# Short blocks between the stages: merged constants, priming on five queues, maxima by TensorE transpose, shared weight preparation

**Profiler page.** How to read it: one execution, slowest core, us unless ns; L and a number is a source line. 1 busy time by engine, 2 the same in 40 slices (tenths; PEclk the granted TensorE clock), 3 DMA queues, 4 the chain that set the end, 5 groups by cost and what they waited for, 6 DMA issues and landing times. The chain is left out here.

```text
span 4103.6 us, 88631 instructions
## 1 busy us (share of the span) xinstructions
PE 3543.8 (86%) x30914; PEld 3043.6 (74%) x30924; DVE 2519.7 (61%) x6705; ACT 2711.9 (66%) x6936; POOL 1581.3 (39%) x1911
## 2 busy tenths in 40 slices
PE   5889888888888847649999999999999985977989
PEld 4777777777777743338888888888888865977989
DVE  4665666566666538855655555556555545679766
ACT  4777777777777737626666666666666652478667
POOL 2666666666666632103333333333333330000000
PEclk8999999999999978979999999999999997999999
DMA  2010001001001012330010000000100003432333
GB/s 71 14 40 28 27 30 38 27 27 40 27 27 40 17 40 67 120 124 14 30 37 27 27 27 27 27 27 31 36 27 27 22 22 139 157 103 83 119 110 117
DMA packets 178715, 209.35 MB, mean 51 GB/s; under 512 B 13154, under 2 KB 151138, under 8 KB 178275
## 3 DMA queue, kind: packets, MB, share of 16 engines
q1 hardware_dynamic: 178274, 203.68, 15.4%
HBM read 133.37 MB, written 70.25 MB: 50 GB/s over the span
## 5 line engine op out<-in xcount | busy, mean ns | idle before, releaser
L1111 POOL TENSOR_TENSOR a_probs<-a_exps,a_inv_sums 128x512 f32<-128x512 f32 x512 | 535.5, 1046 | 803.0 <-DVE a_inv_sums L1084 798.5
L679 POOL TENSOR_TENSOR a_probs<-a_exps,a_inv_sums 128x512 f32<-128x512 f32 x512 | 532.2, 1040 | 437.9 <-DVE a_inv_sums L642 405.3
L989 ACT ACTIVATE a_exps<-a_ps_scores,a_minus_max 128x256 f32<-128x256 f32 x1024 | 480.1, 479 | 181.8 <-DVE a_minus_max L1067 181.8
L536 ACT ACTIVATE a_exps<-a_scores_masked,a_minus_max 128x256 f32<-128x256 f32 x1024 | 515.2, 508 | 115.4 <-DVE a_minus_max L623 114.1
L975 ACT COPY a_pT<-a_ps_pT 128x512 f32<-128x512 f32 x512 | 301.8, 589 | 291.7 <-PE a_ps_pT L930 287.1
L623 DVE CUSTOM_DVE_ANT_0 a_scores_masked<-a_ps_scores,a_minus_mask 128x256 f32<-128x256 f32 x1024 | 389.2, 417 | 104.0 <-PE a_ps_scores L411 73.2
L530 ACT COPY a_pT<-a_ps_pT 128x512 f32<-128x512 f32 x512 | 297.6, 581 | 187.1 <-PE a_ps_pT L446 186.8
L446 PE MATMUL a_ps_pT<-c_ident,a_probs 128*128 128x128 f32 x2048 | 332.5, 286 | 67.9 <-POOL a_probs L679 67.8
L930 PE MATMUL a_ps_pT<-c_ident,a_probs 128*128 128x128 f32 x2048 | 323.1, 280 | 34.8 <-ACT a_pT L975 34.7
L1067 DVE TENSOR_REDUCE a_minus_max<-a_ps_scores 128x2 f32<-128x512 f32 x512 | 344.0, 676 | 4.3 <-PE a_ps_scores L895 3.0
L446 PEld LDWEIGHTS a_ps_pT<-c_ident,a_probs 128*128 128x128 f32 x2048 | 226.1, 143 | 142.3 <-POOL a_probs L679 89.2
(11 more groups left out here) (333 smaller groups left out, 12254.4 us busy)
## 6 DMA issues: line engine op xcount, KB each, us to landing
a_ctx<-in_ctx SPq DMA_DIRECT2D x64, 256.0 KB, 3.2
x<-a_x_new SPq DMA_DIRECT2D x64, 256.0 KB, 2.1
xn<-a_xn_new SPq DMA_DIRECT2D x64, 256.0 KB, 2.1
f1u_xT_hi<-xT_dram SPq DMA_DIRECT2D x64, 256.0 KB, 2.6
f1u_xT_lo<-xT_dram SPq DMA_DIRECT2D x64, 256.0 KB, 2.9
a_x<-in_x SPq DMA_DIRECT2D x32, 256.0 KB, 3.7
a_x_res<-in_x SPq DMA_DIRECT2D x32, 256.0 KB, 3.0
f0u_xn<-xn SPq DMA_DIRECT2D x16, 512.0 KB, 3.8
```

The source lines that it names most:

```text
L536: nc.scalar.activation(exps[:, s % EB, qt, :], scores_masked[:, s % MB, qt, :], ACT.Exp, bias=minus_max[:, s % SB, qt:qt + 1], scale=-1.0, ...
L679: nc.gpsimd.tensor_tensor(probs[:, r % PB], exps[:, r % EB], inv_sums[:, r % SB, :].unsqueeze(2).broadcast_to([P, TT, S]), ALU.mult).then_ ...
L989: nc.scalar.activation(exps[:, s % EB, qt, :], ps_scores[s % SC][:, qt, :], ACT.Exp, bias=minus_max[:, s % SB, qt:qt + 1], scale=1.0, accu ...
L1111: nc.gpsimd.tensor_tensor(probs[:, r % PB], exps[:, r % EB], inv_sums[:, r % SB, :].unsqueeze(2).broadcast_to([P, TT, S]), ALU.mult).then_ ...
```

**Old kernel.**

| what | value |
|---|---|
| profiled execution's own time, and its span | 4105.4 us, 4103.6 us |
| TensorE busy, share of the span | 3543.8 us, 86% |
| VectorE, ScalarE, GpSimd busy | 2519.7 us (61%), 2711.9 us (66%), 1581.3 us (39%) |
| mean granted TensorE clock | 0.962 of full speed |
| last VectorE work of the first weight block ends | 28.2 us |
| the masked attention's maximum is complete; the sigmoid of the first global scale ends | 1515.2 us, 1520.7 us |
| the first feed-forward's weights: whole tiles cleared, first load issued, last result | 1525.8 to 1530.3 us, 1530.4 us, 1557.0 us |
| second global scale: its sigmoid ends, its GpSimd reduce ends | 1685.7 us, 1689.5 us |
| wide attention: weight halves done, first context load issued, first mean and variance ready | 1794.0 us, 1800.0 us, 1804.6 us |
| second feed-forward's weights: loads issued from, first inverse scales ready, last low half done, next block's load issued | 3384.8 us, 3392.7 us, 3423.7 us, 3431.5 us |
| gate maximum of the second feed-forward ready | 3601.9 us |

**Task.**

```python
x = x + tanh(g_xattn[0]) * L0_xattn(layernorm(x), ctx, ...)   # 16 heads of 16
x = x + tanh(g_ffn[0])   * L0_ffn(layernorm(x), ...)          # hidden 704
x = x + tanh(g_xattn[1]) * L1_xattn(layernorm(x), ctx, ...)   # 16 heads of 64
x = x + tanh(g_ffn[1])   * L1_ffn(layernorm(x), ...)          # hidden 768

def _act_fake_quant(x, clip_factor):          # L0_ffn: one scale for the whole tensor
    scale = sigmoid(clip_factor) * max(abs(x)) / 127
    return clip(round(x / scale), -128, 127) * scale
def act_qdq(x):                               # L1_ffn: before, between and behind the products
    scale = maximum(max(abs(x)) / 32767, 1e-12)
    return clip(round(x / scale), -32768, 32767) * scale
def lpbq_dequant(w):                          # L1_ffn weights: one scale for each 32 inputs
    s = maximum(max(abs(wb), axis=-1) / 7, 1e-12)
    return clip(round(wb / s), -8, 7) * s
```

**Patch.** The constants block is gone, and its work stands in the first weight block, where the high halves are made by ScalarE and the order of loads and of VectorE's work is another. `prime` spreads the increments over five engines. `global_scale` and the second feed-forward's weight block take the maximum over partitions by a TensorE transpose of the broadcast column and a VectorE reduce, in place of GpSimd's `partition_all_reduce`. In the first feed-forward's weight block only the padding is cleared, the loads wait for nothing, each weight has a semaphore of its own, and ScalarE widens the integers. In the second feed-forward's weight block the order of weights is up, down, gate in place of gate, up, down. The calls of `global_scale` pass `ident`, and the first attention is given the gates' inputs.

```diff
@@ -52,8 +52,9 @@
         return self.primed[-1]
 
     def prime(self):
-        for sem in self.primed:
-            self.nc.sync.sem_inc(sem, 1)
+        engines = (self.nc.sync, self.nc.scalar, self.nc.vector, self.nc.gpsimd, self.nc.tensor)
+        for k, sem in enumerate(self.primed):
+            engines[k % len(engines)].sem_inc(sem, 1)
         self.nc.all_engine_barrier()
...
@@ -191,6 +166,8 @@
             dst = {"Wq": wq, "Wk": wk, "Wv": wv, "Wo": wo, "W1": w1, "W2": w2}
             stage = {n: ti.sb("stage_" + n, [P, FT, D] if n == "W2" else [P, DT, FF] if n == "W1" else [P, DT, D]) for n in names}
             stage_b1, b1_lo = ti.sb("stage_b1", [P, FF]), ti.sb("b1_lo", [P, FF], F32R)
+            gate_raw = ti.sb("gate_raw", [P, 4])
+            zeroed, ident_done, gate_loaded = ti.sem("zeroed"), ti.sem("ident_done"), ti.sem("gate_loaded")
             loaded = {n: ti.sem("loaded_" + n) for n in names}
             (rows_loaded, mask_loaded, b1_loaded, b1_zeroed, b1_hi_ready, b1_lo_ready, b1_lo_placed, hi_ready, scaled) = (
                 ti.sem(x) for x in ("rows_loaded", "mask_loaded", "b1_loaded", "b1_zeroed", "b1_hi_ready", "b1_lo_ready",
@@ -199,10 +176,16 @@
 
                 @block.sync
                 def _(sp):
-                    for n in names:
+                    def load(n):
                         sp.dma_start(stage[n][:], w[n].rearrange("(k p) n -> p k n", p=P)).then_inc(loaded[n], 16)
+
+                    load("Wq")
                     sp.dma_start(stage_b1[0:1, :], w["b1"].unsqueeze(0)).then_inc(b1_loaded, 16)
                     sp.dma_start(minus_mask[:], w["mask"].rearrange("a b (t p) k -> p (a b t) k", p=P)).then_inc(mask_loaded, 16)
+                    for n in names[1:]:
+                        load(n)
+                    sp.dma_start(gate_raw[:, 0:2], g_xattn.partition_broadcast(P)).then_inc(gate_loaded, 16)
+                    sp.dma_start(gate_raw[:, 2:4], g_ffn.partition_broadcast(P)).then_inc(gate_loaded, 16)
                     for n in rows:
                         sp.dma_start(rows[n][:], w[n].partition_broadcast(P)).then_inc(rows_loaded, 16)
                     sp.wait_ge(b1_lo_ready, 1)
@@ -212,22 +195,31 @@
 
                 @block.gpsimd
                 def _(pool):
+                    nc.gpsimd.memset(ident[:], 0.0).then_inc(zeroed, 1)
+                    nc.gpsimd.memset(eps_tile[:], EPS)
+                    nc.gpsimd.memset(minus_half[:], -0.5)
+                    nc.gpsimd.memset(all_absmax[:], 0.0)
                     nc.gpsimd.memset(raw(b1_rows[:]), 0.0).then_inc(b1_zeroed, 1)
                     nc.gpsimd.memset(raw(ones[:]), 1.0)
                     nc.gpsimd.memset(v[:], 0.0)
+                    pool.wait_ge(zeroed, 1)
+                    nc.gpsimd.affine_select(out=ident[:], in_=ident[:], compare_op=ALU.not_equal, fill=1.0, base=0,
+                                            pattern=[[-1, P]], channel_multiplier=1).then_inc(ident_done, 1)
+
+                @block.scalar
+                def _(act):
+                    act.wait_ge(scaled, 1)
+                    for n, name in enumerate(names):
+                        act.wait_ge(loaded[name], 16)
+                        nc.scalar.copy(dst[name][0][:], stage[name][:]).then_inc(hi_ready, 1)
+                    act.wait_ge(gate_loaded, 32)
+
+                    nc.scalar.activation(gates[:], gate_raw[:], ACT.Tanh)
 
                 @block.vector
                 def _(dve):
-                    nc.vector.tensor_reduce(own_half[:], ident[:].rearrange("p (r a d) -> p a r d", r=ROWS, a=2), axis=AX.XY,
-                                            op=ALU.add)
                     dve.wait_ge(loaded["Wq"], 16)
                     nc.vector.tensor_scalar(stage["Wq"][:], stage["Wq"][:], -DH ** -0.5, None, ALU.mult).then_inc(scaled, 1)
-                    dve.wait_ge(scaled, 1)
-                    for n, name in enumerate(names):
-                        dve.wait_ge(loaded[name], 16)
-                        nc.vector.tensor_copy(dst[name][0][:], stage[name][:]).then_inc(hi_ready, 1)
-                        dve.wait_ge(hi_ready, n + 1)
-                        nc.vector.tensor_tensor(dst[name][1][:], stage[name][:], raw(dst[name][0][:]), ALU.subtract)
                     dve.wait_ge(b1_loaded, 16)
                     dve.wait_ge(b1_zeroed, 1)
                     nc.vector.tensor_copy(b1_rows[0:1, :], stage_b1[0:1, :]).then_inc(b1_hi_ready, 1)
@@ -235,6 +227,12 @@
                     nc.vector.tensor_tensor(b1_lo[0:1, :], stage_b1[0:1, :], raw(b1_rows[0:1, :]), ALU.subtract).then_inc(b1_lo_ready, 1)
                     dve.wait_ge(mask_loaded, 16)
                     nc.vector.tensor_scalar(minus_mask[:], minus_mask[:], -1.0, None, ALU.mult)
+                    for n, name in enumerate(names):
+                        dve.wait_ge(hi_ready, n + 1)
+                        nc.vector.tensor_tensor(dst[name][1][:], stage[name][:], raw(dst[name][0][:]), ALU.subtract)
+                    dve.wait_ge(ident_done, 1)
+                    nc.vector.tensor_reduce(own_half[:], ident[:].rearrange("p (r a d) -> p a r d", r=ROWS, a=2), axis=AX.XY,
+                                            op=ALU.add)
 
...
@@ -1133,18 +1130,19 @@
     return link
 
 
-def global_scale(nc, prefix, absmax_col, qmax, scale, inverse, clip=None, least=1e-12):
+def global_scale(nc, prefix, absmax_col, qmax, scale, inverse, ident, clip=None, least=1e-12):
 
     with ExitStack() as ctx:
         t = Tiles(nc, ctx, prefix)
         everywhere = t.sb("everywhere", [P, 1])
         clip_raw, clip_sigmoid = t.sb("clip_raw", [P, 1]), t.sb("clip_sigmoid", [P, 1])
-        reduced, clip_loaded, clip_done, chain = (t.sem(x) for x in ("reduced", "clip_loaded", "clip_done", "chain"))
+        ps_row = t.ps("ps_row", [P, P])
+        spread, clip_loaded, clip_done, chain = (t.sem(x) for x in ("spread", "clip_loaded", "clip_done", "chain"))
         with nc.Block() as block:
 
-            @block.gpsimd
-            def _(pool):
-                nc.gpsimd.partition_all_reduce(everywhere[:], absmax_col, P, RMAX).then_inc(reduced, 1)
+            @block.tensor
+            def _(pe):
+                nc.tensor.transpose(ps_row[:], absmax_col.broadcast_to([P, P]), ident[:]).then_inc(spread, 1)
 
             if clip is not None:
                 @block.sync
@@ -1159,7 +1157,8 @@
             @block.vector
             def _(dve):
                 link = linker(dve, chain)
-                dve.wait_ge(reduced, 1)
+                dve.wait_ge(spread, 1)
+                link(nc.vector.tensor_reduce(everywhere[:], ps_row[:], axis=AX.X, op=ALU.max))
                 if clip is not None:
                     dve.wait_ge(clip_done, 1)
...
@@ -1201,28 +1200,29 @@
             diag = ti.sb("diag", [P, DT, P])
             ps = [ti.ps(f"ps{i}", [P, 8, P], BF16) for i in range(2)]
             ps_row = ti.ps("ps_row", [P, DT, P])
-            zeroed, loaded, chain, diag_done, full, row_full, evacuated, ready = (ti.sem(x) for x in (
-                "zeroed", "loaded", "chain", "diag_done", "full", "row_full", "evacuated", "ready"))
+            loaded = {n: ti.sem("loaded_" + n) for n in stage}
+            chain, diag_done, full, row_full, evacuated, ints_done, ready = (ti.sem(x) for x in (
+                "chain", "diag_done", "full", "row_full", "evacuated", "ints_done", "ready"))
             with nc.Block() as block:
 
                 @block.sync
                 def _(sp):
-                    sp.wait_ge(zeroed, 3)
                     for n in ("gate", "up"):
                         sp.dma_start(stage[n][:, 0:IT - 1, :],
-                                     w[n][0:(IT - 1) * P, :].rearrange("(t p) h -> p t h", p=P)).then_inc(loaded, 16)
-                        sp.dma_start(stage[n][0:REST, IT - 1, :], w[n][(IT - 1) * P:I, :]).then_inc(loaded, 16)
-                    sp.dma_start(stage["down"][:, :, 0:I], w["down"].rearrange("(t p) i -> p t i", p=P)).then_inc(loaded, 16)
+                                     w[n][0:(IT - 1) * P, :].rearrange("(t p) h -> p t h", p=P)).then_inc(loaded[n], 16)
+                        sp.dma_start(stage[n][0:REST, IT - 1, :], w[n][(IT - 1) * P:I, :]).then_inc(loaded[n], 16)
+                    sp.dma_start(stage["down"][:, :, 0:I], w["down"].rearrange("(t p) i -> p t i", p=P)).then_inc(loaded["down"], 16)
 
                 @block.vector
                 def _(dve):
                     link = linker(dve, chain)
-                    for n in stage:
-                        nc.vector.memset(stage[n][:], 0.0).then_inc(zeroed, 1)
+                    for n in ("gate", "up"):
+                        nc.vector.memset(stage[n][REST:P, IT - 1, :], 0.0)
+                    nc.vector.memset(stage["down"][:, :, I:IT * P], 0.0)
                     nc.vector.memset(ones[:], 1.0)
                     link(nc.vector.tensor_copy(ident_bf[:], ident[:]))
-                    dve.wait_ge(loaded, 16 * 5)
```

(47 more changed lines are left out.)

**Outcome.** Faster: a run takes 1.1% less time than it did.

The changed kernel took 4061.05 us (median of 4, 4053.79 to 4064.81) against 4106.96 us before: ratio 0.9887, 95% interval 0.9875 to 0.9899, or 45.9 us less. The forecast was 4054 us. The profiled execution itself took 4053.79 us, span 4052.0, granted clock 0.967.

What follows compares the result with a forecast made beforehand. TensorE was taken to bound the long loops, which the change leaves alone, with the gain coming from short blocks between them. The terms summed to -52.3 us, so 4054 us, range 4042 to 4068.

Steps and rivals of the forecast that it cites:

- a block's idle time comes off the end one for one: Short blocks between the long loops: TensorE stands still there, so what a block loses leaves the end; sum -52.3 us.
- GpSimd's late operations are code fetched again because of the reduce: Second attention: GpSimd's first operation starts 4.2 us after its input, read as code fetched again after the reduce: -4.2 us.
- the merging: Start of the kernel: merged, loads start near 0.7 us and the first context load comes near 22 us: -14.5 us.
- The two scales that wait for a sigmoid: First feed-forward: the reduce ends after the sigmoid was ready; -3.4 us, and likewise -3.7 us before the down product.
- the weight block of the 8-bit feed-forward: First feed-forward: loads without the wait for cleared tiles, separate waits and widening on ScalarE: -9.5 us.
- Priming on five queues: Start and second attention: about 93 increments spread over five queues; priming in the second attention -4 us.
- The order of the weights: Second feed-forward's weight block: GpSimd's late first scaling gives -9.3 us; the reordering hides little, low halves coming late.
- The warm scales: Three warm reduces took only 0.35 us; transpose plus VectorE reduce costs more there: +1.3 us together.
- the way to no gain: Granted clock falling from 0.962 to about 0.95 over TensorE's work returns 45 us, near 4100; not faster: 0.03 plus 0.01.
- the contention in the weight blocks: Weight blocks: contention of GpSimd with VectorE could cost several us; no chance of its own given.

**Why the prediction was right, and where its terms were off.**

The main cause, stated outright: the change removed waits from short serial blocks in which TensorE stands still, and about half of them belong to one thing, GpSimd's `partition_all_reduce`. With only the reduces replaced by TensorE transposes the kernel took 4078.5 us instead of 4107.0; with all other parts of the change and the GpSimd reduces kept it took 4078.5 as well; with all of it 4056.9 in the same set. So the transposes are worth 28.5 us by themselves and 21.6 us on top of the rest. The other parts (the merged constants, the priming, the 8-bit weights, the order of the 4-bit weights) were not run apart from each other; what each is worth is read from its block in the traces. In the profile of the changed kernel no loop is shorter than before by more than 0.7 us.

**That a block's idle time comes off the end one for one.** Right. The short blocks lost 54.1 us in the profile, the span 51.6, and the loops' own durations stayed within 0.7 us except one. That the 51.6 us came so near the forecast gain of 52.3 is in part luck: the blocks gave 1.8 us more than forecast, and the loop that got longer took 2.7 us of it back.

**That GpSimd's late operations are code fetched again because of the reduce.** Right as to the reduce, and the strongest of the steps; the fetch itself is not shown. In the kernel before, a reduce of 0.38 us in the second feed-forward's weight block stood at 3394.5 us, and the scaling behind it began at 3401.65 after 6.74 us of "issue". In the kernel with the transposes alone the scaling began 0.1 us after its input, the block was 7.9 us shorter, and the wide attention's first GpSimd operation 4.1 us less late. That it follows from the reduce is shown both ways, since with the reduces kept both operations were late again, by "issue". In the kernel before, an instruction that configures GpSimd stands in front of both, by source line (durations in ns, first and last start in us):

```profile
L1100 POOLq MODIFY_POOL_CONFIG  x2: 11/11/11, 1800.1 to 1800.1; - x2
...
L1532 POOLq MODIFY_POOL_CONFIG  x2: 83/83/83, 3394.9 to 3394.9; - x2
```

The first was reached when the stage began, over 100 us after the last reduce, and its operation started 8.8 us later, 4.2 us after its input was ready; the second stands right behind its reduce. With transposes in place of the reduces neither is in the program. That the time is a fetch of code stays argued: the rows call it only "issue", and no DMA packet shows in the trace from 3394.95 to 3401.6 us. The Trainium skill says in "GPSIMD Engine Reference", section 2.1 (Instruction dispatch), that the first call after a library is loaded pays about 6 us with no visible profile instruction; the 6.74 and 6.96 us here (6.96 with the reduces kept) are near that. The same section can't be read as a price of every such load: with no reduce left in the program, the identity's operation began at 1.17 us, right behind the instruction that configures GpSimd, at 1.1.

**What was missed: the same price at the very start.** The prediction put the whole start into the merging (-14.5; -14.9 measured). But with the transposes alone the untouched constants block ended 4.7 us sooner, since the identity no longer waited 7.36 us. Merging hides that wait, the transposes remove it, and the two gains don't add: 5.9 and 13.9 us apart, 14.9 together.

**The two scales that wait for a sigmoid, and the weight block of the 8-bit feed-forward.** Forecast -3.4 and -3.7 for the scales, and both came so. The weights gave -10.9 in place of -9.5. From the finished scale to the first load it took 0.7 us instead of 5.7, since the loads no longer wait for cleared tiles; from there to VectorE's first result 4.0 us less, since it waited 3.6 us for the first weight in place of 8.6 for the last; and what follows in the block took 1.9 us less.

**Priming on five queues.** Forecast -4 in the wide attention, measured -2.6. The gap from the last weight half to the first context load fell from 6.0 to 3.5 us. The term was 1.4 us too large, and the 3.5 us that stay were not taken apart.

**The order of the weights.** The 16-bit feed-forward's weight block was forecast at -9.3 for GpSimd alone, with a new order of weights that hides little. The block gave -10.3: 7.9 by the transposes alone in the old order, and 2.4 more with the new order (2.8 by the new order while GpSimd was still late). The sum was near, its split was not.

**The warm scales.** Three later scales, whose GpSimd reduce did not wait for "issue", were forecast to lose 1.3 us together, and did: a transpose of 0.45 us and a VectorE reduce of 0.29 us with the steps between them, against 0.35 us on GpSimd where it does not wait for "issue".

**The shortfall.** The forecast gain was 52.3 us, the medians gave 45.9 and 50.1. The term that the sum did not have is what the loops give back. One pass of the second feed-forward was 2.7 us longer, by 3.2 us in five more waits of TensorE for late loads and 1.0 us of TensorE's own busy time, less the 1.5 us by which its first matmul came sooner. From its first matmul to its maximum that pass took 150.6 to 151.6 us in the three profiles without GpSimd reduces, and 146.2 and 147.5 in the two with them; that is a pattern in five profiles and not a proof. The cause stays open. The rest goes with the granted clock of the single executions: of the eight of the changed kernel the three at 0.967 took 4053.8 to 4055.0 us, the three at 0.965 took 4058.8 to 4062.3, and those at 0.964 and 0.963 took 4062.1 and 4064.8. In the kernel with the transposes alone no such order was seen, so it is a reading and not a proof. The fall of the clock below its old 0.962, named as the way to no gain, did not come.

**What to carry to other kernels.**

Look at the first operation of an engine after a rare one, not only at the rare one itself: a GpSimd reduce of 0.38 us cost its wait, and then 4 to 7 us more at the next ordinary GpSimd operation on the path, 119 us later in one case. A maximum over partitions by transpose and VectorE reduce costs under 1 us and leaves GpSimd alone; it lost here, by 0.4 us, only where the reduce was warm, that is, where GpSimd's operation before it was a reduce as well. Where two parts of a change remove the same wait, as at the start here, their gains apart add up to more than the whole.

**What the runs showed of the hardware that was not expected.**

The wait of the identity's operation at the start of the program depends on operations that come 1500 us later: 7.36 us in the kernel before, 10.98 in the merged block with the reduces kept, none in either kernel without them, though an instruction that configures GpSimd stands before it in all four. That instruction, by source line, in the kernel before (durations in ns, first and last start in us):

```profile
L94 POOLq MODIFY_POOL_CONFIG  x2: 11/11/11, 1.1 to 1.2; - x2
```

and in the kernel with the transposes alone, where the identity followed at 1.17 us instead of 8.39:

```profile
L94 POOLq MODIFY_POOL_CONFIG  x2: 11/11/11, 1.1 to 1.1; - x2
```

In both programs that wait here, the last GpSimd operation is such a reduce, at 3950.15 us in the kernel before. GpSimd still set up for it when the next execution starts would fit that; no run here tests it.

VectorE waits for GpSimd where the two overlap. In the second feed-forward's weight block the rescaling of 1536 integers per partition took 4.20 us while GpSimd worked, in the changed kernel, and 1.76 right after (timeline, VectorE and two operations of GpSimd):

```profile
3353.30 2.77 POOL L1537 TENSOR_TENSOR f1w_stage_up<-f1w_stage_up,f1w_inv 128x1536 f32<-128x1536 f32 x1 [12.18 <-DVE f1w_inv L1547]
3354.86 1.25 DVE L1546 TENSOR_SCALAR f1w_scale<-f1w_scale 128x48 f32<-128x48 f32 x1
...
3360.07 3.36 POOL L1537 TENSOR_TENSOR f1w_stage_gate<-f1w_stage_gate,f1w_inv 128x1536 f32<-128x1536 f32 x1 [0.61 <-DVE f1w_inv L1547]
3360.83 4.20 DVE L1553 TENSOR_TENSOR f1w_deq_up<-f1w_ints_up,f1w_scale 128x1536 f32<-128x1536 int8 x1
...
3365.94 1.76 DVE L1553 TENSOR_TENSOR f1w_deq_down<-f1w_ints_down,f1w_scale 128x1536 f32<-128x1536 int8 x1
```

Even the 48-element scale took 1.25 us there against 0.19 in the kernel before, where GpSimd had not yet started. It ended at 3356.11 us, 0.04 us after GpSimd's operation; the rescaling ended 1.60 us after GpSimd's, about what it takes alone. Both read as standing still until GpSimd was done. So an earlier GpSimd gives back a part of what it wins: the scalings of the second and third weight each began 0.61 us after the one before had ended, since their inverses came late. Of the contention in the weight blocks that the forecast named as a risk of several us, these 1.2 us are what the change added on GpSimd's path. The Trainium skill, "GPSIMD Engine Reference", section 1 (Specifications), says that the two engines share the way to SBUF, with contention where VectorE runs in a 2-port mode or has two inputs in SBUF. The rescaling has two and agrees; in which mode the 48-element scale ran, which has one, no row here shows.
